# A decoder layer on one core: the probability-times-value product for two key groups at a time, in one PSUM bank with one copy

## The chip, the cores and the metric

One core of a Trainium2 chip. The metric is the device time of one execution in microseconds (us), here the median of three runs. Engines are named as in the profile: PE is TensorE's matmuls, PEld its weight loads, DVE VectorE, ACT ScalarE, POOL GpSimd, SP the queue that issues DMAs.

## The reference

16 sequences (batches) of 256 tokens and width 512 pass through a linear attention with a running sum, a cross-attention to a context of 256 tokens and width 128, and a feed-forward stage with Hadamard rotations and 8-bit quantised activations, each with a residual and a layer norm. The change touches the cross-attention: 32 query heads of depth 16 share 8 key-value groups, four heads to a group.

```python
scores = jnp.einsum('bkgsd,bktd->bkgst', qh, kh) / scale
weights = jax.nn.softmax(scores, axis=-1)
out = jnp.einsum('bkgst,bktd->bkgsd', weights, vh)
```

## The kernel before

The work of a batch is cut into named steps, and each engine runs its steps in an order written out by hand (the strings in `orders`): `s_pv.3@7/2` is step s_pv, index 3, of batch 7, and on TensorE the figure behind the slash is the PSUM bank where its result begins. An engine runs its order strictly; between engines stand semaphores. In a stretch of the order three batches overlap: the linear attention (steps x_) of batch n, the cross-attention (s_) of n - 1 and the feed-forward stage (d_ and c_) of n - 2. From batch 3 on the orders repeat from batch to batch; the first batches (with the preparation of the weights, steps t_) and the last have orders of their own.

PSUM has eight banks of 512 f32. A step's result takes two neighbouring banks, or one (products, x_kst, s_mT, c_dn, d_qx). `fill_begins` makes TensorE wait, before it refills banks, for the reader of the result that last lay there, and `fill_ends` tells the reader that the result is complete.

The cross-attention of a batch, for groups g = 0 to 7: s_max.0 to 15 (line 886) multiply queries by keys, and VectorE takes each row's maximum (line 1326), from which TensorE and a DMA make two extra rows of the query operand (s_mT). s_scores.0 to 15 (line 920; step u is group u // 2, key tile u % 2) multiply again with the maximum taken off, and ScalarE writes the exp into `prob` (line 1048), which holds two groups of two tiles (`prob[:, g % 2, t]`). s_pv.g (line 907) multiplies the probabilities of one group by its values: 2 key tiles x 4 heads, each a matmul of 32 columns of weights and 256 of data in f32, 16 instructions in the trace, into half of a bank; the four heads stand in four 32-partition parts. VectorE copies it to `OT` (line 1337), the last copy also lets POOL refill the values (`vpad`, s_copy). s_out.0 and 1 (line 931) transpose four groups each, and VectorE divides (lines 1343 to 1349). The exp of group g + 2 waits for the product of group g, since it overwrites its probabilities.

Other steps that the text names: x_load transposes x, x_k, x_v, x_q, x_o are the projections (lines 819, 843, 865), x_c the running sum (853, 854), x_split transposes the normed result (875); ScalarE and VectorE split it into three bf16 parts (q0, q1, then q2 on VectorE in x_q2), SP stores them to DRAM (line 721) and gathers them back as stacked queries in twelve DMAs (line 712, six for each half of the heads), for which s_max.0 waits. x_kst transposes the keys, and ScalarE copies the two halves to `kst`, each only after the exps of the batch before that still need that half. c_gate and c_up (969) are the gate and up products, read by ScalarE's Silu (1136) and by VectorE (1399); c_fly are butterflies on VectorE (1418); c_dT transposes, c_H multiplies by the Hadamard matrix (996), ScalarE copies both out (1045) and rounds (c_round, 1158); c_q transposes and c_dn (1014) is the down product.

Of the kernel before, what the change touches and what calls it, by code (L numbers as in the profile page):

```python
# [1546 lines left out]
```

## Time and profile before

| | |
|---|---|
| median of three runs | 1726.19 us (1722.74 to 1726.67) |
| profiled execution, own time | 1722.82 us |
| its span, mean granted TensorE clock | 1721.0 us, 0.974 |
| PE, PEld busy | 1597.4 us, 994.8 us |
| DVE, ACT, POOL busy | 1369.4, 832.8, 177.3 us |
| chain that ended last | PE 80%, ACT 8%, DVE 7% |

The span is the time from the first to the last instruction of one execution; busy is the union of an engine's instructions. In a timeline a row is a run of like instructions: its start, its length, engine, line of the kernel, operation, result <- operands, their number, and in brackets the idle time before it and what ended it. A matmul's end is modelled, so the time of a step is read from its start to the start of the next.

### The profile page before, as it was taken

The page shows a single profiled execution, that of the slowest core. Times are in us where ns is not written, and L with a number is a line of the kernel's source. Part 1 is how long each engine was busy: PE and PEld are TensorE (multiplying, and loading weights), DVE is VectorE, ACT ScalarE, POOL GpSimd, SP SyncE. Part 2 cuts the span into 40 slices and gives each one's busy share as a digit, 9 for nine tenths or more (in the row PEclk, how much of TensorE's full clock was granted, in tenths as well). Part 3 has the DMA queues.
Part 4 walks back from the last instruction along what each step waited for, and adds up shares of the span by engine and source line. Part 5 has one row for each costly group of instructions (what it writes and reads, how often), then busy time and mean ns, then how long its engine had stood idle before and what let it go on. Part 6 is the DMA issues. An engine that isn't in the chain of part 4 may idle for free.

```text
span 1721.0 us, 26038 instructions
## 1 busy us (share of the span) xinstructions
PE 1597.4 (93%) x10424; PEld 994.8 (58%) x10470; DVE 1369.4 (80%) x1791; ACT 832.8 (48%) x818; POOL 177.3 (10%) x154
## 2 busy tenths in 40 slices
PE   7688999999999999999999999999999999997865
PEld 4454566565656656566656656565665656664534
DVE  5788788878788797878878887878879787887846
ACT  1325463554646354554736355464635455463623
POOL 1333101020100101020100102010010102000000
PEclk9898999999999999999999999999999999998978
DMA  5360405050220505040140505032050505004000
GB/s 214 125 141 14 59 14 71 2 83 2 52 33 14 71 14 71 2 70 15 39 46 14 71 2 83 2 56 29 17 69 14 71 2 74 11 22 48 1 13 13
DMA packets 100125, 75.78 MB, mean 44 GB/s; under 512 B 6044, under 2 KB 85148, under 8 KB 99496
## 3 DMA queue, kind: packets, MB, share of 16 engines
q1 hardware_dynamic: 100008, 74.10, 24.6%
q8 instruction: 87, 1.43, 0.4%
q14 instruction: 30, 0.25, 0.1%
HBM read 52.58 MB, written 20.97 MB: 43 GB/s over the span
## 4 chain that ended last, share of the span: by engine, by line
PE 80%; ACT 8%; DVE 7%; issue 3%; POOL 1%; DMA 0%; SPq 0%; POOLq 0%; ACTq 0%; DVEq 0%
PE psum L819 13%; PE psum L969 12%; PE psum L907 7%; PE psum L865 7%; PE psum L996 7%; PE psum L886 6%; PE psum L843 5%; PE psum L920 5%; PE psum L1014 4%; PE psum L988 3%; ACT attn_mem L1048 2%; PE psum L949 2%; ACT ffn_mem L1158 2%; ACT work L1045 2%; ACT kst L1045 2%
## 5 line engine op out<-in xcount | busy, mean ns | idle before, releaser
L1048 ACT ACTIVATE attn_mem<-psum 128x1024 f32<-128x1024 f32 x256 | 252.6, 1022 | 181.0 <-PE psum L907 92.6
L1326 DVE TENSOR_REDUCE mneg<-psum 128x4 f32<-128x1024 f32 x256 | 297.7, 1214 | 30.4 <-PE psum L886 29.2
L1045 ACT ACTIVATE ffn_mem<-psum 128x1024 f32<-128x1024 f32 x160 | 161.4, 1027 | 261.3 <-PE psum L941 127.5
L886 PE MATMUL psum<-kst,attn_mem 96*128 96x256 bf16 x1024 | 137.2, 275 | 20.5 <-ACT attn_mem L1048 14.6
L920 PE MATMUL psum<-attn_mem,kst 98*128 98x512 bf16 x512 | 144.2, 384 | 8.3 <-ACT attn_mem L1048 2.8
L1418 DVE TENSOR_TENSOR ffn_mem<-ffn_mem 128x1024 f32<-128x1024 f32 x128 | 150.7, 1218 | 1.1
L907 PE MATMUL psum<-attn_mem,vpad 128*32 128x256 f32 x2048 | 135.3, 388 | 2.3 <-ACT attn_mem L1048 0.8
L1366 DVE TENSOR_REDUCE ds<-ffn_mem 128x1 f32<-128x2048 f32 x32 | 73.1, 2286 | 77.1 <-ACT ffn_mem L1045 77.1
L886 PEld LDWEIGHTS psum<-kst,attn_mem 96*128 96x128 bf16 x1024 | 95.8, 98 | 64.5 <-ACT attn_mem L1048 29.2
L1399 DVE SCALAR_TENSOR_TENSOR ffn_mem<-psum,sc,ffn_mem 128x1024 f32<-128x1024 f32 x64 | 80.7, 1280 | 62.8 <-ACT ffn_mem L1136 43.0
L1014 PE MATMUL psum<-downT,qdT 128*128 128x512 fp8e4 x512 | 118.6, 386 | 9.4 <-ACT qdT L1045 9.4
L865 PE MATMUL psum<-wT_o,work 128*128 128x512 f32 x256 | 116.6, 598 | 10.0 <-DVE work L1295 8.5
L996 PEld LDWEIGHTS psum<-had,ffn_mem 128*128 128x128 f32 x1024 | 119.3, 192 | 8.8 <-issue 6.4
L996 PE MATMUL psum<-had,ffn_mem 128*128 128x128 f32 x1024 | 123.7, 277 | 0.5 <-ACT ffn_mem L1045 0.4
L819 PE MATMUL psum<-wT_k,work 128*128 128x512 f32 x256 | 115.1, 592 | 6.1 <-ACT work L1045 6.1
L843 PE MATMUL psum<-work,wT_q 128*128 128x256 f32 x512 | 120.2, 379 | 0.0
L969 PE MATMUL psum<-gateT,qd 128*128 128x512 fp8e4 x512 | 119.2, 387 | 1.1 <-ACT qd L1045 1.1
L1048 ACT ACTIVATE work<-psum,neg_one 128x1024 f32<-128x1024 f32 x32 | 35.7, 1114 | 173.2 <-PE psum L819 146.9
L819 PE MATMUL psum<-wT_v,work 128*128 128x512 f32 x256 | 116.7, 599 | 1.3 <-ACT work L1045 1.3
L969 PE MATMUL psum<-upT,qd 128*128 128x512 fp8e4 x512 | 115.7, 379 | 0.0
L1459 POOL TENSOR_TENSOR rstd<-vare,neg_half 128x2 f32<-128x2 f32 x16 | 12.3, 767 | 987.8 <-DVE vare L1225 987.8
L1136 ACT ACTIVATE ffn_mem<-psum,sc 128x1024 f32<-128x1024 f32 x64 | 69.5, 1113 | 64.4 <-PE psum L969 64.2
(152 smaller groups left out, 2510.1 us busy)
## 6 DMA issues: line engine op xcount, KB each, us to landing
attn_mem<-q_dram SPq DMA_DIRECT2D x192, 128.0 KB, 7.2
q_dram<-work SPq DMA_DIRECT2D x48, 256.0 KB, 2.8
x_in<-in_x SPq DMA_DIRECT2D x16, 512.0 KB, 3.7
out<-r SPq DMA_DIRECT2D x32, 256.0 KB, 8.4
ffn_mem<-in_L_ffn_w_gate SPq DMA_DIRECT2D x1, 4096.0 KB, 21.8
ffn_mem<-in_L_ffn_w_up SPq DMA_DIRECT2D x1, 4096.0 KB, 14.3
ffn_mem<-in_L_ffn_w_down SPq DMA_DIRECT2D x1, 4096.0 KB, 12.4
c_in<-in_ctx SPq DMA_DIRECT2D x16, 128.0 KB, 2.2
```

The costliest lines, as they stand in the source:

```text
L819: last = mm(o, xT[:, c, t * P:(t + 1) * P], wT[w][:, c, :], start=False, stop=c == DC - 1)
L843: last = mm(o, wT["q"][:, c, e * P:(e + 1) * P], xT[:, c, :], start=False, stop=c == DC - 1)
L865: last = mm(o, phiq[:, c, t * P:(t + 1) * P], wT["o"][:, c, :], start=False, stop=c == DC - 1)
L886: last = mm(region(f"max{u}", n)[:, i * T:(i + 1) * T], qst[0:KR, GQ * g + i, t * P:(t + 1) * P], kst[0:KR, g, :], start=True, stop=True)
L907: last = mm(region(u, n)[32 * h:32 * h + 32, 0:L], vpad[:, t, g, :], prob[:, g % 2, t, h * L:(h + 1) * L], start=t == 0, stop=t == TT - 1, ...
L920: last = mm(region(v, n)[:, h * L:(h + 2) * L], kst[0:KM, g, t * P:(t + 1) * P], qst[0:KM, GQ * g + h:GQ * g + h + 2, :], start=True, stop ...
L969: last = mm(region(u, n)[:, k * 512:(k + 1) * 512], qxT[:, c, t * P:(t + 1) * P], w[:, c, f0:f0 + 512], start=c == 0, stop=c == DC - 1)
L996: last = mm(region(u, n)[:, c * P:(c + 1) * P], dT[:, 8 * k + c, :], had[:, :], start=True, stop=True)
L1014: last = mm(region(u, n)[:, 0:D], qdT[:, c, :], downT[:, c, :], start=c == 0, stop=c == FC - 1)
L1045: return nc.scalar.activation(dst, src, ACT.Copy)
L1048: return nc.scalar.activation(dst, src, ACT.Exp, **kw)
L1326: nc.vector.tensor_reduce(mneg[:, h, t, GQ * g:GQ * (g + 1)], region(f"max{u}", n).rearrange("p (h t) -> p h t", h=GQ), AX_X, ALU.max, neg ...
```

## The change

s_pv now takes an index p = 0 to 3 and multiplies the groups 2p and 2p + 1: 32 matmul instructions into the two halves of one whole bank, after the exps of all four tiles. One VectorE instruction copies 512 columns. There are four s_pv steps in a batch instead of eight; the exp of an even group from 2 on waits for the whole product of the two groups before. The same matmuls are done. The orders of all engines are written anew: for TensorE (with banks), ScalarE and VectorE one batch of the repeating part stands here, the same stretch before and after; POOL's differs in its first two steps, which are swapped, and SP's in the place of one store at batch 15.

```diff
@@ -605,7 +591,7 @@
         m1_made = [signal(f"m1_made{h}", 1) for h in range(2)]
         m_stacked = [signal(f"m_stacked{h}", 2, 16) for h in range(2)]
         exp_made = signal("exp_made", 2 * NG)
-        OT_made = signal("OT_made", NG)
+        OT_made = signal("OT_made", NG // 2)
         norm_step = [signal(f"norm_step{h}", 2) for h in range(2)]
         r2_made = signal("r2_made", 2)
 
@@ -642,7 +628,7 @@
         reader.update({f"quarter{m}{k}": (weights_made, 4 * m + k + 1) for m in range(3) for k in range(4)})
         reader.update({f"max{u}": (neg_max, u + 1) for u in range(16)})
         reader.update({f"scores{u}": (exp_made, u + 1) for u in range(2 * NG)})
-        reader.update({f"pv{g}": (OT_made, g + 1) for g in range(NG)})
+        reader.update({f"pv{p}": (OT_made, p + 1) for p in range(NG // 2)})
         reader.update({f"gate{j}": (sil_made, j + 1) for j in range(4)})
         reader.update({f"up{j}": (d_made, j + 1) for j in range(4)})
         reader.update({f"dT{t}{'ab'[k]}": (dT_made, 2 * t + k + 1) for t in range(LT) for k in range(2)})
@@ -895,18 +881,19 @@
                         last = tr(region(u, n)[0:NH // 2, t * P:(t + 1) * P], mneg[:, h, t, :], ident[:, :])
                     fill_ends(last, u, n)
 
-                def s_pv(self, n, g):
-
-                    u = f"pv{g}"
+                def s_pv(self, n, p):
+
+                    u = f"pv{p}"
                     fill_begins(pe, u, n)
-                    if g == 0:
+                    if p == 0:
                         after(pe, v_made, n)
-                    after(pe, exp_made, n, 2 * g + 2)
-                    for t in range(TT):
-                        for h in range(GQ):
-                            last = mm(region(u, n)[32 * h:32 * h + 32, 0:L], vpad[:, t, g, :],
-                                      prob[:, g % 2, t, h * L:(h + 1) * L], start=t == 0, stop=t == TT - 1,
-                                      skip_group_check=True)
+                    after(pe, exp_made, n, 4 * p + 4)
+                    for k in range(2):
+                        for t in range(TT):
+                            for h in range(GQ):
+                                last = mm(region(u, n)[32 * h:32 * h + 32, k * L:(k + 1) * L], vpad[:, t, 2 * p + k, :],
+                                          prob[:, k, t, h * L:(h + 1) * L], start=t == 0, stop=t == TT - 1,
+                                          skip_group_check=True)
                     fill_ends(last, u, n)
 
                 def s_scores(self, n, u):
@@ -925,7 +912,7 @@
 
                     u = f"out{h}"
                     fill_begins(pe, u, n)
-                    after(pe, OT_made, n, 4 * (h + 1))
+                    after(pe, OT_made, n, 2 * (h + 1))
                     for t in range(LT):
                         for g in range(4):
                             last = tr(region(u, n)[:, t * D + g * P:t * D + (g + 1) * P],
@@ -1104,7 +1091,7 @@
                 def s_scores(self, n, u):
                     g, t = divmod(u, TT)
                     if t == 0 and g >= 2:
-                        unit_filled(act, f"pv{g - 2}", n)
+                        unit_filled(act, f"pv{g // 2 - 1}", n)
                     unit_filled(act, f"scores{u}", n)
                     exp(prob[:, g % 2, t, :], region(f"scores{u}", n), scale=1.0 / HD ** 0.5).then_inc(exp_made.sem, 1)
 
@@ -1332,9 +1319,10 @@
                     nc.vector.tensor_tensor(mp[:, h, 1, :], region(f"mT{h}", n)[0:NH // 2, 0:L], mp[:, h, 0, :],
                                             ALU.subtract).then_inc(m1_made[h].sem, 1)
 
-                def s_pv(self, n, g):
-                    unit_filled(dve, f"pv{g}", n)
-                    nc.vector.tensor_copy(OT[:, g, :], region(f"pv{g}", n)[:, 0:L]).then_inc(OT_made.sem, 1)
+                def s_pv(self, n, p):
+                    unit_filled(dve, f"pv{p}", n)
+                    nc.vector.tensor_copy(OT[:, 2 * p:2 * p + 2, :].rearrange("p g l -> p (g l)"), region(f"pv{p}", n))\
+                        .then_inc(OT_made.sem, 1)
 
                 def s_out(self, n, h):
                     u = f"out{h}"
```

The orders around the attention of batch 7: TensorE before and after,

```diff
-                x_q.3@8 s_max.10@7/4 s_scores.0@7/2 c_gate.0@6/6 c_gate.1@6/4 c_up.0@6/2 c_up.1@6/0 c_gate.2@6/6 c_gate.3@6/4
-                c_up.2@6/2 c_up.3@6/0 s_scores.1@7/6 s_scores.2@7/4 s_scores.3@7/2 s_max.11@7/6 s_max.12@7/0 s_pv.0@7/4
-                s_scores.4@7/2 s_scores.5@7/4 s_max.13@7/2 s_max.14@7/6 s_max.15@7/4 x_c@8/0 s_scores.6@7/2 s_pv.1@7/6
-                s_mT.1@7/7 s_scores.7@7/4 x_o.0@8/0 c_dT.0.0@6/2 c_dT.0.1@6/4 s_scores.8@7/6 s_pv.2@7/2 s_pv.3@7/3 c_H.0.0@6/4
-                s_scores.9@7/6 x_o.1@8 s_scores.10@7/2 s_scores.11@7/4 c_H.0.1@6/6 c_dT.1.0@6/0 s_scores.12@7/2 s_scores.13@7/4
-                s_pv.4@7/6 s_scores.14@7/0 s_pv.5@7/7 s_scores.15@7/2 s_pv.6@7/6 c_dT.1.1@6/4 c_H.1.0@6/6 c_H.1.1@6/4 c_q.0@6/0
-                s_out.0@7/6 s_pv.7@7/4 x_split@8/2 x_kst.0@8/5 x_kst.1@8/0 c_dn.0@6/1 x_load@9/6 c_q.1@6/4 s_out.1@7/2 x_k.0@9/0
+                d_hx@6/0 s_max.5@7/2 x_q.0@8/4 s_max.6@7/6 s_max.7@7/0 x_q.1@8 s_max.8@7/2 s_max.9@7/6 x_q.2@8 s_max.10@7/0
+                s_mT.0@7/2 d_qx@6/3 x_q.3@8 c_gate.0@6/6 c_gate.1@6/2 s_scores.0@7/0 s_max.11@7/4 c_up.0@6/6 c_up.1@6/2
+                c_up.2@6/4 c_gate.2@6/0 c_gate.3@6/6 c_up.3@6/2 s_scores.1@7/0 s_scores.2@7/6 s_scores.3@7/4 s_scores.4@7/2
+                s_scores.5@7/0 x_c@8/6 s_pv.0@7/4 x_kst.0@8/5 s_scores.6@7/6 s_scores.7@7/2 s_max.12@7/0 x_kst.1@8/4
+                s_max.13@7/6 x_o.0@8/2 s_max.14@7/0 x_o.1@8 s_max.15@7/6 c_dT.0.0@6/0 s_pv.1@7/5 s_mT.1@7/0 c_dT.0.1@6/6
+                c_H.0.0@6/2 c_H.0.1@6/6 s_out.0@7/0 s_scores.8@7/2 s_scores.9@7/6 s_scores.10@7/0 s_scores.11@7/2 c_dT.1.0@6/6
+                c_dT.1.1@6/0 s_pv.2@7/5 c_H.1.0@6/2 s_scores.12@7/6 c_H.1.1@6/0 s_scores.13@7/2 s_scores.14@7/6 s_scores.15@7/0
+                c_q.0@6/2 x_split@8/6 s_pv.3@7/5 c_dn.0@6/2 x_load@9/0 s_out.1@7/6 c_q.1@6/4 x_k.0@9/2 c_dn.1@6/4 x_k.1@9
+                s_max.0@8/0 s_max.1@8/6 x_v.0@9/4 d_hT@7/0 s_max.2@8/6 s_max.3@8/2 x_v.1@9 s_max.4@8/0 d_hx@7/6 s_max.5@8/2
```

ScalarE,

```diff
-                x_kst.1@7 x_q1@7 x_load@8 c_q.1@5 x_k.1@8 d_hT@6 d_hx@6 d_round@6 s_mT.0@7 d_qx@6 x_q.3@8 s_scores.0@7
-                c_gate.0@6 c_gate.1@6 c_gate.2@6 c_gate.3@6 s_scores.1@7 s_scores.2@7 s_scores.3@7 s_scores.4@7 s_scores.5@7
-                s_scores.6@7 s_mT.1@7 s_scores.7@7 c_dT.0.0@6 c_dT.0.1@6 s_scores.8@7 c_H.0.0@6 s_scores.9@7 s_scores.10@7
-                s_scores.11@7 c_H.0.1@6 c_dT.1.0@6 s_scores.12@7 s_scores.13@7 c_round.0@6 c_dT.1.1@6 s_scores.14@7 c_H.1.0@6
-                s_scores.15@7 c_H.1.1@6 c_q.0@6 x_split@8 x_kst.0@8 c_round.1@6 x_kst.1@8 x_q1@8 x_load@9 c_q.1@6 x_k.1@9 d_hT@7
+                c_round.1@5 x_kst.1@7 x_q1@7 x_load@8 c_q.1@5 x_k.1@8 d_hT@6 d_hx@6 d_round@6 s_mT.0@7 d_qx@6 x_q.3@8 c_gate.0@6
+                c_gate.1@6 s_scores.0@7 c_gate.2@6 c_gate.3@6 s_scores.1@7 s_scores.2@7 s_scores.3@7 s_scores.4@7 s_scores.5@7
+                s_scores.6@7 s_scores.7@7 x_kst.0@8 c_dT.0.0@6 s_mT.1@7 c_dT.0.1@6 c_H.0.0@6 c_H.0.1@6 s_scores.8@7 s_scores.9@7
+                s_scores.10@7 s_scores.11@7 c_dT.1.0@6 c_round.0@6 c_dT.1.1@6 c_H.1.0@6 s_scores.12@7 c_H.1.1@6 s_scores.13@7
+                s_scores.14@7 s_scores.15@7 c_q.0@6 x_split@8 c_round.1@6 x_kst.1@8 x_q1@8 x_load@9 c_q.1@6 x_k.1@9 d_hT@7
```

VectorE.

```diff
-                s_max.7@7 d_qx@6 s_mT.0@7 s_max.8@7 s_max.9@7 s_max.10@7 x_q.3@8 c_up.0@6 c_up.1@6 c_fly.0.0@6 c_fly.0.1@6
-                c_up.2@6 c_up.3@6 c_fly.0.2@6 s_pv.0@7 s_max.11@7 s_max.12@7 s_max.13@7 s_max.14@7 s_max.15@7 x_ctx@8
-                c_fly.0.3@6 s_mT.1@7 s_pv.1@7 c_fly.1.0@6 c_fly.1.1@6 s_pv.2@7 c_fly.1.2@6 s_pv.3@7 c_fly.1.3@6 x_o.1@8
-                c_H.0.1@6 s_pv.4@7 s_pv.5@7 x_norm@8 s_pv.6@7 c_qd.0@6 c_H.1.1@6 s_out.0@7 s_pv.7@7 x_split@8 c_qd.1@6 c_dn.0@6
+                s_mT.0@7 s_max.10@7 x_q.3@8 s_max.11@7 c_up.0@6 c_up.1@6 c_fly.0.0@6 c_fly.0.1@6 c_up.2@6 c_up.3@6 c_fly.0.2@6
+                c_fly.1.0@6 x_ctx@8 c_fly.0.3@6 s_pv.0@7 c_fly.1.1@6 s_max.12@7 s_max.13@7 c_fly.1.2@6 s_max.14@7 c_fly.1.3@6
+                s_max.15@7 x_o.1@8 s_mT.1@7 s_pv.1@7 x_norm@8 s_out.0@7 c_H.0.1@6 c_qd.0@6 s_pv.2@7 c_H.1.1@6 s_pv.3@7 x_split@8
```

## Rows read from the trace of the kernel before

**Rows 1.** Part 1 of the page: busy time, share of the span, instructions.

```profile
PE 1597.4 (93%) x10424; PEld 994.8 (58%) x10470; DVE 1369.4 (80%) x1791; ACT 832.8 (48%) x818; POOL 177.3 (10%) x154
```

**Rows 2.** Windows of 40 us: length, PE, PEld, DVE, ACT, POOL busy, PEclk, DMA, GB/s.

```profile
880.00:920.00 40.00, 38.48 (x229) 22.86 (x228) 34.70 (x39) 19.82 (x21) 0.00 (x0) 1.00 0.01 2
...
1640.00:1680.00 40.00, 22.92 (x96) 12.56 (x96) 19.85 (x28) 10.22 (x10) 0.87 (x1) 0.74 0.02 7
```

**Rows 3.** Waits of TensorE: total us, times, longest.

```profile
PE psum L886 <- ACT attn_mem L1048: 14.6, 31, 0.6
...
PE psum L819 <- ACT work L1045: 7.5, 16, 1.5
```

**Rows 4.** Timeline of TensorE around products: start, us, line, operation.

```profile
824.98 1.93 PE L907 MATMUL psum<-attn_mem,vpad 128*32 128x256 f32 x32
826.84 2.05 PE L996 MATMUL psum<-had,ffn_mem 128*128 128x128 f32 x16
...
837.30 1.07 PE L907 MATMUL psum<-attn_mem,vpad 128*32 128x256 f32 x16
838.30 0.60 PE L920 MATMUL psum<-attn_mem,kst 98*128 98x512 bf16 x2
```

**Rows 5.** Timeline of TensorE, from the last gate steps to x_o.

```profile
803.81 3.62 PE L969 MATMUL psum<-upT,qd 128*128 128x512 fp8e4 x16
807.26 1.46 PE L920 MATMUL psum<-attn_mem,kst 98*128 98x512 bf16 x6
809.06 1.03 PE L886 MATMUL psum<-kst,attn_mem 96*128 96x256 bf16 x8 [0.34 <-ACT attn_mem L1048]
...
814.25 0.60 PE L853 MATMUL psum<-upper,work 128*128 128x256 f32 x2
...
816.87 0.60 PE L920 MATMUL psum<-attn_mem,kst 98*128 98x512 bf16 x2
```

**Rows 6.** Timeline of ScalarE, the same stretch.

```profile
795.42 1.28 ACT L1136 ACT_TABLE_LOAD   x1 [0.56 <-PE psum L969]
796.71 2.12 ACT L1136 ACTIVATE ffn_mem<-psum,sc 128x1024 f32<-128x1024 f32 x2
...
805.20 1.28 ACT L1048 ACT_TABLE_LOAD   x1
807.89 2.85 ACT L1048 ACTIVATE attn_mem<-psum 128x1024 f32<-128x1024 f32 x3 [1.41 <-PE psum L920]
```

**Rows 7.** Timeline of VectorE, the same stretch.

```profile
801.87 4.75 DVE L1418 TENSOR_TENSOR ffn_mem<-ffn_mem 128x1024 f32<-128x1024 f32 x4
806.55 2.47 DVE L1399 SCALAR_TENSOR_TENSOR ffn_mem<-psum,sc,ffn_mem 128x1024 f32<-128x1024 f32 x2
```

**Rows 8.** Timeline of TensorE, x_split of two batches and on to s_max.0.

```profile
750.87 1.09 PE L875 MATMUL psum<-ident,y 128*128 128x128 f32 x8
...
848.89 1.09 PE L875 MATMUL psum<-ident,y 128*128 128x128 f32 x8
849.82 1.06 PE L800 MATMUL psum<-ident,kst_in 128*98 128x128 bf16 x16
...
867.81 0.38 PE L817 MATMUL psum<-brow,bsel 128*128 128x512 bf16 x1
...
871.46 0.60 PE L886 MATMUL psum<-kst,attn_mem 96*128 96x256 bf16 x4
871.89 0.38 PE L817 MATMUL psum<-brow,bsel 128*128 128x512 bf16 x1
```

**Rows 9.** The sixth gather of q: its issue on SP, its time to landing.

```profile
862.58 0.45 SPq L712 DMA_DIRECT2D attn_mem<-q_dram  x1
...
attn_mem<-q_dram SPq DMA_DIRECT2D x1, 128.0 KB, 6.7
```

**Rows 10.** Groups of instructions by line, VectorE copies out of PSUM.

```profile
L1337 DVE COPY OT<-psum 128x256 f32<-128x256 f32 x128 | 52.2, 417 | 9.5 <-PE psum L907 7.7
...
L1036 DVE COPY wT_v<-psum 128x1024 f32<-128x1024 f32 x1 | 1.2, 1225 | 0.1
```

More of the change, by code:

```diff
@@ L498, in decoder_layer @@
[L498 to L501 removed]
+                t_quarter.1.0@0 t_quarter.1.1@0 x_v.1@1 s_max.0@0 t_lower.1.3@0 s_max.1@0 s_max.2@0 s_max.3@0 s_max.4@0
@@ new lines, in decoder_layer @@
+                d_hx@0 x_v.1@2 d_qx@0 s_max.2@1 s_max.3@1 s_max.4@1 s_max.5@1 s_max.6@1 s_max.7@1 x_q.3@2 s_mT.0@1 c_up.0@0
+                c_up.1@0 c_fly.0.0@0 s_max.8@1 s_max.9@1 c_fly.0.1@0 s_max.10@1 c_fly.0.2@0 s_max.11@1 c_fly.0.3@0 c_up.2@0
+                c_up.3@0 s_pv.0@1 c_fly.1.0@0 x_ctx@2 c_fly.1.1@0 s_max.12@1 s_max.13@1 c_fly.1.2@0 s_max.14@1 c_fly.1.3@0
+                s_max.15@1 x_o.1@2 s_mT.1@1 s_pv.1@1 x_norm@2 s_out.0@1 c_H.0.1@0 c_qd.0@0 s_pv.2@1 c_H.1.1@0 s_pv.3@1 x_split@2
@@ new lines, in decoder_layer @@
+                s_max.15@2 x_o.1@3 s_mT.1@2 s_pv.1@2 x_norm@3 s_out.0@2 c_H.0.1@1 c_qd.0@1 s_pv.2@2 c_H.1.1@1 s_pv.3@2 x_split@3
+                c_qd.1@1 c_dn.0@1 x_q2@3 s_out.1@2 d_ln@2 c_norm.0@1 c_dn.1@1 d_norm@2 c_norm.1@1 d_had@2 s_max.0@3 s_max.1@3
+                x_k.1@4 s_max.2@3 s_max.3@3 x_v.1@4 s_max.4@3 s_max.5@3 d_hx@2 s_max.6@3 s_max.7@3 d_qx@2 s_max.8@3 s_max.9@3
+                s_mT.0@3 s_max.10@3 x_q.3@4 s_max.11@3 c_up.0@2 c_up.1@2 c_fly.0.0@2 c_fly.0.1@2 c_up.2@2 c_up.3@2 c_fly.0.2@2
@@ new lines, in decoder_layer @@
+                s_max.8@12 s_max.9@12 s_mT.0@12 s_max.10@12 x_q.3@13 s_max.11@12 c_up.0@11 c_up.1@11 c_fly.0.0@11 c_fly.0.1@11
+                c_up.2@11 c_up.3@11 c_fly.0.2@11 c_fly.1.0@11 x_ctx@13 c_fly.0.3@11 s_pv.0@12 c_fly.1.1@11 s_max.12@12
+                s_max.13@12 c_fly.1.2@11 s_max.14@12 c_fly.1.3@11 s_max.15@12 x_o.1@13 s_mT.1@12 s_pv.1@12 x_norm@13 s_out.0@12
+                c_H.0.1@11 c_qd.0@11 s_pv.2@12 c_H.1.1@11 s_pv.3@12 x_split@13 c_qd.1@11 c_dn.0@11 x_q2@13 s_out.1@12 d_ln@12
@@ new lines, in decoder_layer @@
+                s_max.15@13 x_o.1@14 s_mT.1@13 s_pv.1@13 x_norm@14 s_out.0@13 c_H.0.1@12 c_qd.0@12 s_pv.2@13 c_H.1.1@12
+                s_pv.3@13 x_split@14 c_qd.1@12 c_dn.0@12 x_q2@14 s_out.1@13 d_ln@13 c_norm.0@12 c_dn.1@12 d_norm@13 c_norm.1@12
+                d_had@13 s_max.0@14 s_max.1@14 x_k.1@15 s_max.2@14 s_max.3@14 x_v.1@15 s_max.4@14 s_max.5@14 d_hx@13 s_max.6@14
+                s_max.7@14 d_qx@13 s_max.8@14 s_max.9@14 s_mT.0@14 s_max.10@14 x_q.3@15 s_max.11@14 c_up.0@13 c_up.1@13
```

590 lines of the change are left out of this document (279 added, 311 removed).

## The prediction

> **What bounds the kernel now.** I read part 1 of the page first. TensorE is busy for 93% of the span, VectorE for 80%, ScalarE for 48% [rows 1]. A mean hides stages, so the windows of 40 us come next. In the middle of the run TensorE is busy for 38.5 of 40 us at the full granted clock; the holes lie towards the ends, where one window shows 22.9 of 40 at a mean granted clock of 0.74 [rows 2]. So the time is TensorE's own work, in an order that repeats batch by batch. The same step of two successive batches (the transposes of x_split) stands 98.02 us apart (750.87 and 848.89 [rows 8]). Third, the waits of TensorE: the largest repeating ones are for a PSUM bank that ScalarE's exp still holds (14.6 us in 31 waits, two in each batch) and for the copy of xT (7.5 us in 16) [rows 3]: 0.94 + 0.47 = **1.4 us of waits in a batch**. Whatever the change adds to or takes from these 98 us is paid some 13 times: the attention of batches 2 to 14 runs in the repeating order.
>
> **The change, part by part.**
>
> *Fewer products, on TensorE.* No matmul is removed. A lone product step of 16 instructions takes 1.00 us to the next start, two in a row 1.86 [rows 4]: going back from 32-column to 128-column matmuls costs 0.14. The entry isn't shown alone; I take 0.1 for it, between 0 and the 0.14 of the exit. Before, the eight products of a batch stand in seven places (2 and 3 are neighbours), after in four. Three joins at 0.24 save **0.7 us a batch**.
>
> *Fewer copies, on VectorE.* 128 copies of 256 columns at 417 ns become 64 of 512. A copy of 1024 columns takes 1225 ns, so 512 lie on the line between at some 0.69 us (bounds 0.42 and 0.83) [rows 10]. Some 9 us of VectorE, which isn't the bound: nothing on the path.
>
> *The exp buffer.* `prob` holds two groups. Before, the exp of group g+2 waited for the product of g, so one half was filled while the other was read. Now product p needs all four exp tiles of both groups, and the next exp needs the whole product done. ScalarE stands still meanwhile, and behind the waiting exp its next exps, x_kst.0 and c_dT.0.0. Its 48% would cover that, but score tiles already in PSUM stand still with it, and TensorE waits for their banks.
>
> *The new order*, written out by hand for every engine, decides what this costs. Three things in it matter.
> 1. Scores come in runs of up to five, with fewer row-max steps (read by VectorE) among them. A score step takes TensorE about 0.43 us (as the row-max step of four matmuls, 871.46 to 871.89 [rows 8]) and ScalarE 0.95 (three exps in 2.85 [rows 6]).
> 2. x_kst.1 moves forward on TensorE, into bank 4 right after the first product, while ScalarE still copies it after c_round.1, since it must wait for the batch's last exp. Bank 4 is parked until past the end of stretch 2 below, and the two-bank steps have three slots left instead of four.
> 3. scores.0 moves on ScalarE between c_gate.1 and c_gate.2. Exp and Silu each load their table at a change, 1.28 us [rows 6], so a batch has four loads in place of two.
>
> I follow one batch, from the first matmul of c_gate.0 as 0. Releases: a bank is refilled 0.15 after ScalarE's end (exp of 807.89, first of three, 1.02 long, to 809.06 [rows 5, 6]); a reader starts 0.24 after a filled step's end (taken likewise from 795.42).
>
> *Stretch 1, to x_o.0.* Eight gate/up steps at 1.73 (two from 803.81 to 807.26 [rows 5]), scores.0 and s_max.11 put scores.1 at 14.83, with 0.13 of wait for the first Silu. VectorE: c_up.1 ends at 9.4, then four butterflies in 4.75 and c_up.2, c_up.3 in 2.47 [rows 7], to 16.6. scores.4 refills c_up.3's banks: 16.7 instead of 16.14, **0.56**. ScalarE: c_gate.2 is filled at 11.4, load 1.28, two Silu 2.12 [rows 6], load 1.28: exps from 16.4, ending at 17.4, 18.3, 19.2. scores.5 refills scores.1's banks, **0.39**; x_c those of scores.2, **0.48**. x_c takes 2.62 (814.25 to 816.87 [rows 5]), then the pair 1.97 with its entry, to 23.0. Only now may the exps of scores.4 to 7 run: 24.2, 25.1, 26.0, 27.0. scores.7, s_max.12 and x_o.0 refill the banks of scores.4, 5 and 7 and wait **0.34, 0.48, 0.46**. Together 2.8.
>
> *Stretch 2, to x_split.* scores.8 to 11 follow each other in 1.73; the step behind them, in the banks of scores.9, could start when the second exp has ended and released, at 0.63 (807.26 to 807.89 [rows 5, 6]) + 1.02 + 0.95 + 0.15 = 2.75: 1.0 of wait, wherever in the run it falls. In scores.13 to 15, ScalarE first copies c_H.1.1: scores.15 waits 0.45 for that bank, c_q.0 another 0.5 for the exp of scores.13. Together 2.0.
>
> *Stretch 3, x_split to s_max.0.* s_max.0 needs q, stored to DRAM and gathered back. The sixth gather, issued at 862.58, landed 6.7 later [rows 9]: 869.3, or 20.4 after x_split began, and s_max.0 began at 871.46: 2.2 to spare. In the new order x_v.0 (867.81 to 871.46, 3.65) and both x_kst (849.82, 1.06 [rows 8]) leave this stretch and a pair product (1.97) enters it: s_max.0 would come 22.57 - 3.65 - 1.06 + 1.97 = 19.8 after x_split. The gather comes later, since q2 is made behind c_dn.0 on VectorE and c_dn.0 runs 1.97 - 1.06 = 0.9 later: 21.3. TensorE waits **1.5**. On SP's queue all else keeps its place: the store of q still stands behind the fetch of the next context, which waits for POOL's copy of the values and so for the last product's copy, about as late as before. POOL's swap of its first two steps and SP's at batch 15 lie beside other work; if that cover went, they would cost a copy of under 1 us once.
>
> **Sum.** -0.7 + 2.8 + 2.0 + 1.5 - 1.4 = **+4.2 us a batch**, times 13 = 55. The profiled execution took 1722.8 us (span 1721.0), 3.4 under the median of 1726.2; 1722.8 + 55 = 1778, and I forecast **1777 us**. Orders of batches 0, 1 and 15 differ throughout and their waits can't be followed so; the nearest row is the tail's window with 17 us idle [rows 2], of which half could come or go: 8 us either way, taken as 0. For a batch I allow 2.8 to 5.2, as several waits are differences of half a microsecond: 1751 to 1798 with the ends.
>
> A page bears on one price. The load at 795.42 takes 1.28 and the Silu starts at 796.71, directly behind it [rows 6]. The Trainium skill, "ScalarE: Activation LUTs", section "What ACT_TABLE_LOAD costs", adds a drain of about 1380 ns to each switch; by it the exps of stretch 1 would come up to 2.8 us later and the time would be near 1813. The row shows no such gap here.
>
> **The rivals.**
> *The joins win (faster).* If the new waits stay under 2.1 us a batch, the three joins decide. With the waits of before unchanged, TensorE gains 0.7 a batch: 16 x 0.7 = 11, 1712 on this profile, 1715 for the median. For it: all its terms lie on the bound engine, and VectorE has 9 us more room. Against it: three of four slots and the 0.95 exp. The drain is what the Trainium skill, "TensorEngine Tiling (Array Packing)", section "Key Properties", says of changing the tiling mode; rows 4 agree with 0.14 us.
> *Only the exp coupling costs.* If stretch 2 stays tight, because TensorE's waits in stretch 1 let the others catch up, a batch costs -0.7 + 2.8 - 1.4 = 0.7, or 2.2 with the gather's 1.5: 1732 to 1752.
> *Nothing.* The waits equal the joins: within 5 us of 1726.
> *Worse.* Batches 0, 1 and 15, where TensorE has no spare work to put between, lose more than 8 us besides, or a change of table has a gap behind it that no row shows: 1798 to 1815.
>
> **How the numbers follow.** Chances: the forecast 0.60, the coupling alone 0.16, the joins 0.12, nothing 0.08, worse 0.04. About 0.3% (5 us) is what a measurement of this kernel can tell from no change. Faster is 0.12, same 0.08, slower the other three, 0.80. The forecast's own range is 1751 to 1798; to hold some 8 in 10 it reaches down through the coupling case and ends there: 1730 to 1800, with the joins, nothing and worse left out.
>
> **What would show it.** In the profile after: 64 copies of 128x512 at about 0.69 us; product rows of 32 in one piece, 1.86 long; the same x_split step some 102 us apart; TensorE's waits for exp (L1048 of before) risen from under 1 to about 4 us a batch; a wait of about 1.5 us for the gather in nearly every batch where before there was none; four table loads in a batch in place of two. If the batches stand 97.3 us apart, the waits I followed don't exist and the joins decide; if they stand near 99, it is the coupling alone. If the period holds and the time doesn't, the ends moved.

## The result, and the profile after

The changed kernel takes 1762.42 us (median of four runs, 1760.47 to 1765.17) against 1726.43 us for the kernel before on the same chip (median of four): a ratio of **1.0209**, 95% interval 1.0182 to 1.0236. It is 36 us slower; the forecast was 51 us slower, 1777, in a range of 1730 to 1800. The profiled execution took 1765.17 us, its span is 1763.3 us, 42.3 us more than the span of before, at a mean granted clock of 0.970.

Part 1 of the page after answers to [rows 1]; below it groups of instructions by line (busy us, mean ns of one | idle time before, and its releaser). Behind the removed lines the code stands 13 or 14 lines higher: L907 is now s_scores, L894 s_pv, L872 s_max, L1035 the exp.

```profile
PE 1608.1 (91%) x10424; PEld 1001.1 (57%) x10470; DVE 1371.4 (78%) x1727; ACT 870.8 (49%) x846; POOL 183.4 (10%) x154
...
L1324 DVE COPY OT<-psum 128x512 f32<-128x512 f32 x64 | 43.7, 683 | 30.9 <-PE psum L894 30.9
...
L1123 ACT ACT_TABLE_LOAD x31 | 39.8, 1283 | 72.8 <-PE psum L956 72.8
L1035 ACT ACT_TABLE_LOAD x30 | 38.5, 1283 | 0.5
```

The parts that were simple came as forecast: 64 copies of 683 ns in place of 128 of 417 [rows 10], and two table loads of each kind in a batch in place of one (31 and 30 against 17 and 16 in the kernel before). TensorE's busy time rose by 11 us though not a matmul was added; a busy time that is modelled holds waits too.

Where the 42 us lie: TensorE's timeline, rows of x_split in batches 3, 8, 9 and 15 with what follows in one of them.

```profile
373.71 1.07 PE L861 MATMUL psum<-ident,y 128*128 128x128 f32 x8
...
876.13 1.06 PE L861 MATMUL psum<-ident,y 128*128 128x128 f32 x8
...
976.37 1.06 PE L861 MATMUL psum<-ident,y 128*128 128x128 f32 x8
977.37 1.93 PE L894 MATMUL psum<-attn_mem,vpad 128*32 128x256 f32 x32
979.23 3.63 PE L1001 MATMUL psum<-downT,qdT 128*128 128x512 fp8e4 x16
...
1580.02 1.07 PE L861 MATMUL psum<-ident,y 128*128 128x128 f32 x8
```

A pair takes 977.37 to 979.23 = 1.86 us, as forecast. Twelve steps from batch 3 to batch 15 take 1580.02 - 373.71 = 1206.31 us, before 1535.66 - 358.76 = 1176.90 (rows of the same step there): 100.53 against 98.08, **2.45 us a batch** and 29.4 in all. The mean granted clock over these twelve batches is 1.00 in both kernels (windows 359:1536 of before, 374:1580 after), so the 2.45 isn't the clock's. Up to batch 3 the kernel lost 15.0 us, and behind the last x_split it gained 2.1.

The waits of TensorE after, as in [rows 3]:

```profile
PE psum L907 <- ACT attn_mem L1035: 14.2, 38, 1.3
PE psum L872 <- DMA attn_mem<-q_dram: 10.0, 6, 5.7
...
PE psum L851 <- ACT attn_mem L1035: 6.7, 14, 0.5
PE psum L907 <- DVE ffn_mem L1387: 6.5, 14, 0.5
...
PE psum L907 <- ACT ffn_mem L1032: 5.6, 14, 0.4
...
PE psum L872 <- ACT attn_mem L1035: 4.5, 14, 0.3
...
PE psum L993 <- ACT attn_mem L1035: 3.9, 14, 0.3
...
PE psum L839 <- ACT attn_mem L1035: 3.6, 13, 0.3
```

The reader is to see short waits in 13 or 14 batches each, at the very steps that the hand replay named: scores.4 for VectorE's c_up.3 (6.5 / 14 = 0.46 us idle), x_c (0.28), s_max.12 (0.32), x_o.0 (0.48), scores.15 for c_H.1.1 (0.40), c_q.0 (0.28). Idle time is not the whole wait, since the modelled end of the matmul before covers a part of it; and that of x_o.0 holds a bias matmul (line 849, 0.22 us) that has no record there. Starts show the waits better, as the time by which a step comes later than the 0.43 us of a score or row-max step: scores.4 0.63 (forecast 0.56), scores.5 0.33 (0.39), x_c 0.44 (0.48), scores.7 0.39 (0.34), s_max.12 0.49 (0.48), x_o.0 0.44 (0.46); scores.10 and c_dT.1.0 together 0.98 (1.0), scores.15 0.56 (0.45), c_q.0 0.44 (0.5). That is **4.7 us a batch, against 4.8 forecast**. The wait for the gather comes in six batches alone.

### The profile page after: what moved, and what is told of

It is laid out like the page before. It is cut to its first block, busy times and chain, and to the rows that moved or that the text cites. A ratio compares the mean times of both kernels' runs of the same rounds, so it can differ in the third digit from the quotient of the medians.

```text
span 1763.3 us, 25938 instructions
## 1 busy us (share of the span) xinstructions
PE 1608.1 (91%) x10424; PEld 1001.1 (57%) x10470; DVE 1371.4 (78%) x1727; ACT 870.8 (49%) x846; POOL 183.4 (10%) x154
## 4 chain that ended last, share of the span: by engine, by line
PE 70%; ACT 13%; DVE 7%; DMA 4%; issue 4%; SPq 1%; POOL 0%; ACTq 0%; POOLq 0%; DVEq 0%
PE psum L805 10%; PE psum L956 10%; ACT attn_mem L1035 7%; PE psum L851 7%; PE psum L894 6%; PE psum L983 6%; PE psum L829 5%; PE psum L872 5%; PE psum L1001 5%; PE psum L975 3%; DMA attn_mem<-q_dram 3%; PE psum L936 2%; PE psum L839 2%; PE psum L907 1%; PE psum L993 1%
## 5 line engine op out<-in xcount | busy, mean ns | idle before, releaser
L1313 DVE TENSOR_REDUCE mneg<-psum 128x4 f32<-128x1024 f32 x256 | 304.3, 1218 | 42.2 <-PE psum L872 41.7
L1035 ACT ACTIVATE attn_mem<-psum 128x1024 f32<-128x1024 f32 x256 | 245.3, 1028 | 92.7 <-PE psum L894 60.6
L907 PE MATMUL psum<-attn_mem,kst 98*128 98x512 bf16 x512 | 141.8, 381 | 31.3 <-ACT attn_mem L1035 14.2
L872 PE MATMUL psum<-kst,attn_mem 96*128 96x256 bf16 x1024 | 147.9, 276 | 20.3 <-DMA attn_mem<-q_dram 10.0
L872 PEld LDWEIGHTS psum<-kst,attn_mem 96*128 96x128 bf16 x1024 | 96.3, 98 | 86.1 <-issue 24.7
L894 PE MATMUL psum<-attn_mem,vpad 128*32 128x256 f32 x2048 | 127.4, 391 | 2.2 <-ACT attn_mem L1035 2.1
L1035 ACT ACTIVATE work<-psum,neg_one 128x1024 f32<-128x1024 f32 x32 | 35.7, 1116 | 175.8 <-PE psum L805 140.7
L907 PEld LDWEIGHTS psum<-attn_mem,kst 98*128 98x128 bf16 x512 | 41.8, 97 | 100.8 <-ACT attn_mem L1035 36.2
```

Of the source, the lines that this page charges most:

```text
L872: last = mm(region(f"max{u}", n)[:, i * T:(i + 1) * T], qst[0:KR, GQ * g + i, t * P:(t + 1) * P], kst[0:KR, g, :], start=True, stop=True)
L894: last = mm(region(u, n)[32 * h:32 * h + 32, k * L:(k + 1) * L], vpad[:, t, 2 * p + k, :], prob[:, k, t, h * L:(h + 1) * L], start=t == 0, ...
L907: last = mm(region(v, n)[:, h * L:(h + 2) * L], kst[0:KM, g, t * P:(t + 1) * P], qst[0:KM, GQ * g + h:GQ * g + h + 2, :], start=True, stop ...
L1035: return nc.scalar.activation(dst, src, ACT.Exp, **kw)
L1313: nc.vector.tensor_reduce(mneg[:, h, t, GQ * g:GQ * (g + 1)], region(f"max{u}", n).rearrange("p (h t) -> p h t", h=GQ), AX_X, ALU.max, neg ...
```

## The experiments

The measure is the step from one x_split to the next, from the same two timeline rows of each kernel (batches 3 and 15, divided by 12), read from the one execution of each that was profiled. The four times of the changed kernel lie 4.7 us apart, 0.4 a batch if all of it lay in these twelve, so a difference below that is weak evidence. Times are medians of the runs, with the ratio to the kernel before where there were several.

| kernel | x_split of batch 3, of 15 | step, us | time, us (ratio) |
|---|---|---|---|
| before | 358.76, 1535.66 | 98.08 | 1726.43 |
| changed | 373.71, 1580.02 | 100.53 | 1762.42 (1.0209) |
| a_half | 372.55, 1570.77 | 99.85 | 1755.09 (1.0167, 1.0147 to 1.0188) |
| a_free | 372.44, 1570.17 | 99.81 | 1754.08 |
| b_alone | 369.74, 1591.98 | 101.85 | 1782.6 (1.0338, 1.0313 to 1.0363) |
| b_half | 369.91, 1598.88 | 102.41 | 1787.69 |
| b_mixed | 360.42, 1553.36 | 99.41 | 1745.95 (1.0133, 1.0112 to 1.0154) |
| a_gather | 373.03, 1601.79 | 102.40 | 1787.38 (1.0357, 1.0336 to 1.0377) |
| a_tables | 371.41, 1584.23 | 101.07 | 1768.67 (1.0246, 1.0227 to 1.0265) |
| a_kst | 371.91, 1599.86 | 102.33 | 1788.06 |
| a_kst2 | 371.48, 1596.51 | 102.09 | 1785.66 |
| a_best | 369.77, 1571.00 | 100.10 | 1757.28 (1.0186, 1.0151 to 1.0222) |
| a_xc | 372.72, 1590.80 | 101.51 | 1774.17 |
| a_xc_half | 373.84, 1574.65 | 100.07 | 1759.54 (1.0192, 1.0162 to 1.0221) |

Names with a_ start from the changed kernel, those with b_ from the kernel before.

### Is it the whole pair that the exps wait for? (a_half, a_free)

```diff
-                    after(pe, exp_made, n, 4 * p + 4)
                     for k in range(2):
+                        after(pe, exp_made, n, 4 * p + 2 * k + 2)
...
+                        if k == 0:
+                            last.then_inc(pv_half.sem, 1)
...
-                        unit_filled(act, f"pv{g // 2 - 1}", n)
+                        if g % 2:
+                            unit_filled(act, f"pv{g // 2 - 1}", n)
+                        else:
+                            after(act, pv_half, n, g // 2)
```

> The changed kernel, its order untouched, with the whole-pair wait undone in both directions: TensorE starts a pair's first half when the exps of its first group are done, and ScalarE may overwrite that half of the prob buffer when the first 16 products are issued and done, instead of all 32. Theory 1 (the coupling of the exps to the whole pair is a main part of the loss): the step from one x_split to the next falls from a mean of 100.6 us to about 99.6, some 13 us of the kernel, and the exps of ScalarE wait about 1 us less at each of three pairs. Rival (the new order and its banks are the loss; the exps would be late anyway): the step stays within 0.2 us of 100.6 and the time within 3 us.

Measured: 99.85 us, 0.68 less. ScalarE's row at the fifth exp (timeline; idle time and its releaser in brackets), changed kernel and then a_half:

```profile
942.07 3.77 ACT L1035 ACTIVATE attn_mem<-psum 128x1024 f32<-128x1024 f32 x4 [3.97 <-PE psum L894]
```

```profile
936.88 3.84 ACT L1038 ACTIVATE attn_mem<-psum 128x1024 f32<-128x1024 f32 x4 [3.10 <-PE psum L895]
```

The idle time fell from 3.97 to 3.10 us, by half a pair (L894 and, in a_half, L895). The bound of this cause is a_free, in which no exp waits for a product:

```diff
-                                          prob[:, k, t, h * L:(h + 1) * L], start=t == 0, stop=t == TT - 1,
+                                          wT["v"][:, 2 * k + t, (h % 2) * L:(h % 2 + 1) * L], start=t == 0, stop=t == TT - 1,
...
                     if t == 0 and g >= 2:
-                        unit_filled(act, f"pv{g // 2 - 1}", n)
```

> The changed kernel with the exps freed from the products: the product reads a constant tile of the same shape (the value weights) in place of the probabilities, so ScalarE need not wait for a product before it overwrites a half; TensorE still waits for all four exps of a pair, and all instructions stay. Left out: the use of the probabilities in the product. Theory 1: the wait of the exps for the pairs is worth more than the half wait gave back (0.7 us): the step falls from a mean of 100.5 us to 98.5 to 99.5. Rival (the rest is banks, ScalarE's run of six exps and the gather): no lower than 99.6 us.

Measured: 99.81 us, no lower than a_half. So the exps' wait for products is worth 0.7 of the 2.45 us, and the half wait recovers all of it. Theory 1 was too large here; the other 1.75 lies elsewhere, as the rival said.

### The pair alone, in the order of before (b_alone, b_half, b_mixed)

```diff
-  s_max.11@7/6 s_max.12@7/0 s_pv.0@7/4 s_scores.4@7/2 ... s_scores.6@7/2 s_pv.1@7/6 s_mT.1@7/7 ... s_scores.14@7/0 s_pv.5@7/7
+  s_max.11@7/6 s_max.12@7/0 s_pv.0@7/4 s_scores.4@7/2 ... s_scores.6@7/2 s_mT.1@7/7 ... s_scores.14@7/0 s_pv.2@7/7
```

> The kernel before with the pair alone put in: its order of steps, with the product of groups 0 and 1 where group 0 stood and the other pairs where the second group of each stood; the code and the waits of a pair are those of the changed kernel. Theory 1 (the coupling is the loss): the x_split step rises from 98.0 us to 99 to 100, since the first pair waits for four exps where the first group waited for two, and the exps of groups 2 and 3 wait for the whole pair. Rival (the new order is the loss): the step falls to about 97.3 us, 98.0 less the 0.7 us that three or four entries into the narrow product save.

Measured: 101.85 us. Alone the pair costs 3.8 us a batch, more than any theory said; the new order, which I had counted as its cause, wins 1.3 us back. With half waits:

> The pair in the order of before (as in b_alone) with the whole-pair wait undone in both directions (as in a_half). Theory 1 (of the 3.8 us that b_alone lost in a step, most is ScalarE waiting for a whole pair before it may overwrite its half): the x_split step falls from 101.85 us to about 100. Rival (the loss is TensorE standing still in the middle of the queue until the exps of the pair's second group are done, which a half wait doesn't change): it falls by less than 0.7 us, to 101.1 or more. If neither, and it falls to 97.4, the coupling was all in the wait on the first half.

Measured: 102.41 us, no gain. But every batch from the third on has a stretch at the lower granted clock (the last section), so the total doesn't separate the two theories. By parts: from c_gate.0 to x_o.0, where that stretch lies, a batch takes 1.4 us more than in b_alone (28.6 against 27.2), and from x_o.0 to x_split, at the full clock, 0.9 less (31.2 against 32.1). The third kernel does it another way: groups 0 and 1 stay single, and the rest become pairs with half waits, where the order of before has them nearly side by side.

```diff
-  s_scores.13@7/4 s_pv.4@7/6 s_scores.14@7/0 s_pv.5@7/7 s_scores.15@7/2 s_pv.6@7/6 c_dT.1.1@6/4
+  s_scores.13@7/4 s_scores.14@7/0 s_pv.3@7/7 s_scores.15@7/2 c_dT.1.1@6/4
```

> The kernel before, with pairs only where its order has the two products next to each other or nearly so: groups 0 and 1 stay single, groups 2 and 3 (already adjacent), 4 and 5 (group 4 moved behind one score step) and 6 and 7 (group 6 moved to the place of group 7) become pairs with one copy, and the exps wait for their own half alone. If the pair itself is sound and only its coupling costs, the x_split step falls by about 0.5 us (two entries into the narrow product at 0.24 us each) to 97.5, some 6 us off the kernel before (ratio 0.996). If the later release of group 4's and 6's buffers costs the exps more than the joins save: 98.1 to 99 us, ratio 1.000 to 1.012.

Measured: 99.41 us, ratio 1.0133: the other side of the expectation, and slower than it reached. Up to scores.13 its batch equals that of before to 0.01 us; then TensorE's timeline shows what a product was good for. Before (L920 is s_scores, L907 a single product of 16):

```profile
838.83 1.07 PE L907 MATMUL psum<-attn_mem,vpad 128*32 128x256 f32 x16
839.84 0.60 PE L920 MATMUL psum<-attn_mem,kst 98*128 98x512 bf16 x2
840.52 1.07 PE L907 MATMUL psum<-attn_mem,vpad 128*32 128x256 f32 x16
841.52 1.09 PE L988 MATMUL psum<-ident,ffn_mem 128*128 128x128 f32 x8
842.45 3.74 PE L996 MATMUL psum<-had,ffn_mem 128*128 128x128 f32 x32
```

and b_mixed (L916 is s_scores, L901 a pair):

```profile
845.05 0.59 PE L916 MATMUL psum<-attn_mem,kst 98*128 98x512 bf16 x2 [0.40 <-ACT ffn_mem L1041]
845.58 1.93 PE L901 MATMUL psum<-attn_mem,vpad 128*32 128x256 f32 x32
847.88 0.59 PE L916 MATMUL psum<-attn_mem,kst 98*128 98x512 bf16 x2 [0.37 <-ACT attn_mem L1044]
848.80 1.07 PE L984 MATMUL psum<-ident,ffn_mem 128*128 128x128 f32 x8 [0.32 <-ACT attn_mem L1044]
849.70 1.95 PE L992 MATMUL psum<-had,ffn_mem 128*128 128x128 f32 x16
851.97 2.02 PE L992 MATMUL psum<-had,ffn_mem 128*128 128x128 f32 x16 [0.32 <-ACT ffn_mem L1041]
```

Before, three products of 1.00 us (the first is in [rows 4]) stand between score steps, and none of the rows has a wait. In b_mixed four steps wait 0.40, 0.37, 0.32 and 0.32 for ScalarE, and ScalarE in turn waits for the pair (idle 1.80 us ahead of the exp of scores.12):

```profile
846.71 1.94 ACT L1044 ACTIVATE attn_mem<-psum 128x1024 f32<-128x1024 f32 x2 [1.80 <-PE psum L901]
```

The single products were the work that TensorE did while ScalarE's queue moved on. From scores.13 to c_q.0 a batch of before takes 9.25 us with three of them in it, one of b_mixed 9.76 with one pair: (9.76 - 1.86) - (9.25 - 3.00) = 1.65, some 1.7 us more of waits, against two joins at 0.24.

### The gather and the tables (a_gather, a_tables)

```diff
-  x_k.1@8 s_max.0@7/6 s_max.1@7/0 x_v.0@8/4
+  x_k.1@8 x_v.0@8/4 s_max.0@7/6 s_max.1@7/0
```

> The changed kernel with one step moved back on TensorE: x_v.0 stands ahead of s_max.0 and s_max.1 again, as before the change, so that TensorE has some 3 us more to do before it needs the gathered rows. Theory 1 (the gather's landing is part of the loss, about 0.6 us in a mean batch, unevenly: the x_split steps of 101.36 us are those that wait longest): the waits of s_max.0 for the gather vanish, the steps become even near 100.0, some 7 us less in the kernel. Rival (the wait for the gather only covers another wait, of the exps of x_k.1 on ScalarE or of s_max on VectorE): steps unchanged within 0.2 us.

Measured: 102.40 us, 1.9 slower. I had moved TensorE's step alone; VectorE's order still has s_max.0 and s_max.1 ahead of x_k.1, so it stood still for 1.80 us until TensorE reached them, and TensorE then waited for VectorE:

```profile
807.17 2.35 DVE L1313 TENSOR_REDUCE mneg<-psum 128x4 f32<-128x1024 f32 x2 [1.80 <-PE psum L872]
```

```profile
808.49 1.06 PE L928 MATMUL psum<-ident,ffn_mem 128*128 128x128 f32 x8 [0.93 <-DVE mneg L1313]
...
810.80 0.60 PE L872 MATMUL psum<-kst,attn_mem 96*128 96x256 bf16 x4 [0.53 <-DVE work L1264]
```

The wait for the gather did go, so theory 1 holds for that; the price of the new place can't be read from it, only that VectorE's order belongs to the step.

```diff
-  s_max.10@7/0 s_mT.0@7/2 d_qx@6/3 x_q.3@8 c_gate.0@6/6 c_gate.1@6/2 s_scores.0@7/0
+  s_mT.0@7/2 s_max.10@7/0 d_qx@6/3 x_q.3@8 s_scores.0@7/0 c_gate.0@6/6 c_gate.1@6/2
```

> The changed kernel with scores.0 ahead of c_gate.0 on TensorE and ScalarE (s_mT.0 one step earlier on TensorE, so that the maxima are there in time), in 13 batches: two table loads a batch instead of four. Theory 1 (the two loads of 1.28 us stand on the way from c_gate.2 to the first exps): 0.2 to 0.7 us a batch less, 3 to 9 us of the kernel. Rival 1 (VectorE's butterflies and s_pv.0 behind them set the pace, the loads are hidden): no change within 2 us. Rival 2 (scores.0 waits for the stacked maxima and TensorE stands still): slower by up to 1 us a batch.

Measured: 101.07 us, 0.5 slower, rival 2. TensorE waits for the stacked maxima, though two loads went:

```profile
920.03 0.60 PE L907 MATMUL psum<-attn_mem,kst 98*128 98x512 bf16 x2 [0.18 <-DMA attn_mem<-mp]
```

From c_gate.0 to x_o.0 a batch became 0.56 us shorter (27.10 to 26.54, means of starts over eleven batches), from s_max.0 to c_gate.0 1.2 longer, of which 0.44 is scores.0 itself. The 0.56 lie behind scores.1: it stands 14.88 us behind c_gate.0 in both kernels, since c_up.0 now waits for as long as scores.0 had taken there. So the loads and the place of scores.0 were on the path, but the other place costs more.

### The parked bank (a_kst, a_kst2, a_best)

```diff
-  x_c@8/6 s_pv.0@7/4 x_kst.0@8/5 s_scores.6@7/6 s_scores.7@7/2 s_max.12@7/0 x_kst.1@8/4 s_max.13@7/6
+  x_c@8/6 s_pv.0@7/2 s_scores.6@7/0 s_scores.7@7/4 s_max.12@7/6 s_max.13@7/2
...
-  x_split@8/6 s_pv.3@7/5 c_dn.0@6/2
+  x_split@8/2 s_pv.3@7/4 x_kst.0@8/5 x_kst.1@8/0 c_dn.0@6/1
```

> The changed kernel with x_kst.0 and x_kst.1 moved back behind x_split on TensorE and ScalarE's copy of x_kst.0 moved with it, from batch 3 on, and the banks dealt out anew over four slots of two banks (oldest first), so that no bank is parked from the first pair to the end of the batch. Theory (three slots instead of four make the waits in the second half, scores.9, scores.10 and scores.15, some 1.9 us a batch): the step falls by 0.5 to 1.5 us from 100.5. Rival (those waits are for ScalarE's order of copies and exps, not for a bank): within 0.3 us of 100.5.

Measured: 102.33 us, 1.8 slower: from x_o.0 to x_split a batch takes 0.7 us less, from x_split to c_gate.0 2.8 more, of which the two x_kst steps are 1.2. A bank order made by one rule for a whole batch loses more ahead of c_gate.0 than it wins in the second half.

> As a_kst, but the first half of a batch keeps the changed kernel's banks exactly; only from c_dT.0.0 on are the banks dealt over four slots instead of three, since x_kst.0 and x_kst.1 stand behind x_split again (batches 5 to 14). The first trial of this made the waits ahead of scores.9, scores.10 and scores.15 shrink by 1.6 us a batch but raised others in the first half, where its dealing took slots that are read late. Theory (the parked bank 4 is the loss in the second half): the step falls from 100.5 to about 99.0 us. Rival (what TensorE doesn't wait for there it waits for later, at c_H.1.0 or x_split, as ScalarE sets the pace): 100.2 us or more.

Measured: 102.09 us in the mean, about 102.5 in the batches with the new order. Again a stretch at the lower clock lies in most of them. But two of those without one (both with a wait for the gather) take 102.2 us, where the changed kernel takes 101.4 and 101.3 in the same two batches, so the freed bank is no gain at the full clock either. Together with the half waits it doesn't occur:

> a_kst2 and the half waits of a_half in one kernel. If both losses are what they seem and add up (0.7 us of the whole-pair wait, up to 1.6 us of the parked bank), the step is 98.3 us, that of the kernel before within 0.3, and the kernel comes to 1.006 to 1.012 of the kernel before, the rest being its beginning. If the parked bank is no cause: as a_half, 99.8 us and 1.017.

Measured: 100.10 us, 1.0186. From c_dT.0.0 to c_q.0 a batch takes 20.3 us in a_best and 21.3 in a_half and in the changed kernel, so the parked bank does cost 1.0 us there. But x_kst.0 and x_kst.1 had stood in waits of the first half: from the end of the first pair to x_o.0 a_half takes 3.3 us with them and a_best 3.1 without, and behind x_split they cost 1.2. The step I called a loss was a filler too, and the theory falls as an account of the time.

### The ring exp, pair, exp (a_xc, a_xc_half)

```diff
-  s_scores.5@7/0 x_c@8/6 s_pv.0@7/4 x_kst.0@8/5
+  s_scores.5@7/2 s_pv.0@7/4 x_c@8/0 x_kst.0@8/5
```

> The changed kernel with one step taken out of the pair's way, in every batch from the third: TensorE computes the first pair straight behind scores.5 and x_c after it, where the changed kernel has x_c (2.8 us) ahead of the pair; VectorE's copy of the pair stands ahead of x_ctx in the same way, and the banks are renamed to fit. In the trace of the changed kernel ScalarE stands still for 3.97 us between the fourth and the fifth exp, 2.0 us of them while TensorE runs x_c with all four exps done. Theory 1 (the loss is the ring exp, pair, exp around the two-group buffer, and x_c stands in it): the fifth exp comes some 2 us earlier, TensorE waits 0.6 us more ahead of the pair, the waits behind it (scores.7, s_max.12, s_max.13, x_o.0: 1.9 us a batch) shrink to 0.5 or less, and the step falls from 100.5 to about 99.6 us. Rival (TensorE waits as long at the pair as it did behind it: with two groups to a pair someone must stand still there): 100.2 us or more.

Measured: 101.51 us in the mean; 100.3 in a batch at the full clock, the rival's number, and 101.9 in one with a stretch at the lower.

> a_xc with the half waits of a_half. Theory 1: TensorE no longer waits ahead of the pair (exps 0 and 1 are done before scores.5 ends), the fifth exp starts after the first half, some 3 us earlier than in the changed kernel, and the step falls to 98.7 us (98.4 to 99.2); the kernel comes to 1.007 to 1.012 of the kernel before. Rival: the exps run ahead and wait for the score products instead, 99.4 us or more.

Measured: 100.07 us, the rival. ScalarE's timeline shows that the ring was loosened, and what came in its place; under it TensorE's.

```profile
936.41 1.94 ACT L1039 ACTIVATE attn_mem<-psum 128x1024 f32<-128x1024 f32 x2 [0.27 <-PE psum L896]
941.05 1.94 ACT L1039 ACTIVATE attn_mem<-psum 128x1024 f32<-128x1024 f32 x2 [2.71 <-PE psum L911]
```

```profile
942.23 0.60 PE L874 MATMUL psum<-kst,attn_mem 96*128 96x256 bf16 x4 [0.84 <-DVE work L1289]
```

The fifth exp waits 0.27 us instead of 3.97. Yet x_o.0 begins no earlier, 63.3 us behind x_load in the mean against 63.1 in a_half: s_max.12 now waits for x_ctx, which stands on VectorE behind two butterflies. VectorE had no gap there all the time:

```profile
935.72 2.35 DVE L1413 TENSOR_TENSOR act_f<-ffn_mem 128x1024 f32<-128x1024 f32 x2
938.00 0.68 DVE L1331 COPY OT<-psum 128x512 f32<-128x512 f32 x1
938.60 2.35 DVE L1413 TENSOR_TENSOR ffn_mem<-ffn_mem 128x1024 f32<-128x1024 f32 x2
940.87 1.21 DVE L1289 SCALAR_TENSOR_TENSOR work<-work,psum 128x1024 f32<-128x1024 f32 x1
```

## Why the prediction was right in direction and too large in size

*The joins and the copies* were right: 1.86 us a pair, 683 ns a copy.

*That the coupling and the order cost more than the joins save* was right in sign: b_alone (+3.8 us a batch) and b_mixed (+1.3) show it with the order of before, a_half and a_free size the wait of the exps at 0.7. Of the three things in the new order that I blamed, none could be undone at a gain, so as causes they aren't shown: the tables and the parked bank cost where I said (0.56 and 1.0 us), and both places pay for something else. I took the new order for the cause of the loss; against the pair in the old order it is a repair.

*The replay* held: scores.1 came 14.88 us after c_gate.0 (14.83 forecast), and the waits that were followed came to 4.7 us against 4.8, each within 0.11. So the 1.75 us a batch by which 4.2 missed 2.45 lie in the other two terms. The sum by stretch, from means of starts over the twelve batches:

| stretch | before | forecast by the sum | after |
|---|---|---|---|
| x_split to s_max.0 | 22.57 | 20.9 | 20.08 |
| s_max.0 to c_gate.0 | 20.07 | 23.3 | 22.91 |
| c_gate.0 to x_split | 55.44 | 58.1 | 57.54 |

*The gather* is the term that was mis-sized, 0.8 us. I had TensorE arrive 19.8 us behind x_split and the rows 21.3, a wait of 1.5 in nearly every batch. TensorE arrived as forecast, but s_max.0 began 20.1 behind in the mean and waited in four of these twelve batches alone, 0.2 to 1.1 us. I had read the landing from one batch of before, that of 848.89, where the five gathers ahead of the sixth take 4.2 us to issue (the first stood at 858.35, the sixth at 862.58 [rows 9]). In ten of the twelve batches of before they take 2.6. In the batch ahead, that of 750.87, the sixth lands 762.90 + 7.1 - 750.87 = 19.1 behind x_split and not 20.4:

```profile
760.33 2.52 SPq L712 DMA_DIRECT2D attn_mem<-q_dram  x5
...
762.90 0.45 SPq L712 DMA_DIRECT2D attn_mem<-q_dram  x1
...
attn_mem<-q_dram SPq DMA_DIRECT2D x1, 128.0 KB, 7.1
```

After, in the batch of 876.13:

```profile
886.15 2.55 SPq L698 DMA_DIRECT2D attn_mem<-q_dram  x5
...
888.75 0.45 SPq L698 DMA_DIRECT2D attn_mem<-q_dram  x1
...
attn_mem<-q_dram SPq DMA_DIRECT2D x1, 128.0 KB, 7.0
```

The first was issued 0.6 us later than before (10.0 us behind x_split against 9.5), near the 0.9 forecast, and the spacing is the same, so the sixth landed 19.6 behind x_split. With 19.1 for 20.4, the prediction's own sum gives 20.0 and a wait of 0.2. Why the sixth comes late in some batches stays open. A second slip hid a part of this: the sum also took off the 0.47 of x_k.0's wait for the copy of xT, which lies in the same stretch and can't bring s_max.0 forward while that waits for the gather.

*The waits of before that go*, 1.4, were too few by some 0.9. They were read as idle time. By starts the two ahead of s_max.11 and s_max.13 are 0.51 and 0.80 (idle 0.34 and 0.62), and scores.5, s_pv.6 and x_q.0 come 0.2, 0.15 and 0.3 late with an idle time of 0.12 at most, since the modelled end of a matmul covers it.

*The ends*, taken as 0 with 8 either way, cost 12.9: up to batch 3 15.0 more, behind the last x_split 2.1 less. What they consist of stays open. From the first to the second x_split the kernel before took 90.7 us, b_mixed 90.5, b_alone 95.3, and kernels with the changed program there anything from 95.3 (a_best) to 99.4 (the changed kernel), at a mean granted clock from 75 to 170 us of 0.88 and 0.81. So the pair of groups 0 and 1 seems to cost some 4.7 there, and a part may go with the clock.

That 1762 came as near to 1777 as it did is luck in part. Of the forecast's 55 us twelve batches at 4.2 are 50.4, and they cost 29.4; the rest, one batch of 4.2, stands against the 12.9 of the ends. One miss took back a good part of the other. The 2.45 itself lies below the 2.8 to 5.2 that I allowed for a batch.

Of the rivals, *the joins win* failed, since the waits took more than three joins save; *only the exp coupling costs* rested on a tight stretch 2, and stretch 2 did wait (2.0 us), the time lying between it and the forecast. By the drain of about 1380 ns a switch that the Trainium skill, "ScalarE: Activation LUTs", section "What ACT_TABLE_LOAD costs", adds to a load, the prediction estimated a time near 1813. The profile after shows none, ahead of the load or behind it: a Silu ends at 924.23, the load follows, and the exp starts 1.31 us after that end.

```profile
922.11 2.12 ACT L1123 ACTIVATE ffn_mem<-psum,sc 128x1024 f32<-128x1024 f32 x2
924.24 1.28 ACT L1035 ACT_TABLE_LOAD   x1
925.54 1.02 ACT L1035 ACTIVATE attn_mem<-psum 128x1024 f32<-128x1024 f32 x1
```

No kernel here beats the one before. The nearest, b_mixed, is at 1.0133. Not tried: the place of VectorE's butterflies, which the last run names as the next bound of the first stretch, and a `prob` of four groups.

## What to carry to other kernels

In an order written out by hand, a short step that can run at any time is worth its place: joining two of them saves an entry and an exit (an estimated 0.24 us here) and takes away the work that covered waits (1.7 us in b_mixed). Before joining, ask of each step which wait it fills, and which buffer its longer form holds; here two groups to a product used up the whole double buffer. A step moved on TensorE and not on its reader cost 1.9 us (a_gather).
